# Queries and keys transposed without padding, keys kept twice with one head of each pair zeroed, and the first and last tiles written out in orders of their own

**Trace summary.** One profiled execution on the slowest core, in us unless ns is written; L12 is line 12 of the kernel. 1 busy time (PEld: TensorE's weight loads), 2 busy tenths in 40 slices (PEclk: granted clock), 3 DMA queues, 4 the chain that ended last, 5 costly groups with the idle time before them and its releaser, 6 DMA issues.

```text
span 298.6 us, 7427 instructions
## 1 busy us (share of the span) xinstructions
PE 269.0 (90%) x2500; PEld 203.5 (68%) x2500; DVE 225.9 (76%) x482; ACT 136.5 (46%) x357; POOL 160.6 (54%) x250
## 2 busy tenths in 40 slices
PE   1796886899999999999999999999999999897855
PEld 2444464778777777777787778787878787675633
DVE  2637855897979898988889888888897969785330
ACT  1126171655463646555555554454545563432210
POOL 2053467766668365848493748575664564515000
PEclk9999699999999999999999999999999999999975
DMA  7982100000000000000000000000000000000000
GB/s 201 364 262 76 68 2 0 3 2 18 2 19 2 4 16 3 21 0 20 2 20 2 20 0 20 1 21 3 18 2 19 2 20 0 21 1 20 2 19 18
DMA packets 7869, 9.80 MB, mean 33 GB/s; under 512 B 1556, under 2 KB 6676, under 8 KB 7704
## 3 DMA queue, kind: packets, MB, share of 16 engines
q1 hardware_dynamic: 6472, 7.36, 7.4%
q10 hardware_dynamic: 1360, 1.97, 2.1%
HBM read 7.22 MB, written 2.11 MB: 31 GB/s over the span
## 4 chain that ended last, share of the span: by engine, by line
PE 82%; DVE 7%; ACT 3%; issue 3%; POOL 3%; ACTq 1%; POOLq 0%; DVEq 0%
PE ps L256 40%; PE ps L251 21%; PE ps L338 10%; PE ps L380 5%; PE ps L379 4%; PE ps L265 2%; DVE negm L728 2%; DVE ps L720 2%; DVE shifted L736 1%; POOL down_g L988 1%; ACT h2T L489 1%; PE ps L273 1%; ACT sq L508 1%; POOL t L964 0%; DVE hm L844 0%
## 5 line engine op out<-in xcount | busy, mean ns | idle before, releaser
L560 ACT ACTIVATE expT<-ps 128x512 f32<-128x512 f32 x64 | 38.1, 595 | 42.5 <-PE ps L251 42.5
L971 POOL TENSOR_SCALAR_AFFINE_SELECT prev_p<-expT 128x512 f32<-128x512 f32 x48 | 33.3, 694 | 41.3 <-ACT expT L560 41.3
L256 PE MATMUL ps<-wqkv_s,hT 128*128 128x512 f32 (+1 forms) x128 | 52.4, 536 | 2.1 <-ACT hT L489 2.1
L979 POOL TENSOR_SCALAR_AFFINE_SELECT own_p<-expT 128x512 f32<-128x512 f32 x64 | 41.1, 643 | 10.1 <-ACT expT L560 9.9
L251 PE MATMUL ps<-ident,shifted 128*128 128x128 f32 x256 | 40.3, 281 | 5.4 <-DVE shifted L736 5.1
L736 DVE TENSOR_TENSOR shifted<-ps,negm 128x512 f32<-128x512 f32 x64 | 43.6, 687 | 1.7
L920 POOL TENSOR_TENSOR rs<-ve,pow_s 128x1 f32<-128x1 f32 x32 | 17.5, 546 | 48.9 <-DVE ve L783 32.7
L728 DVE TENSOR_REDUCE negm<-ps 128x8 f32<-128x1024 f32 x32 | 39.2, 1225 | 4.0
L251 PEld LDWEIGHTS ps<-ident,shifted 128*128 128x128 f32 x256 | 30.1, 143 | 14.6 <-issue 7.2
L256 PE MATMUL ps<-up_s,h2T 128*128 128x264 f32 (+1 forms) x128 | 35.6, 403 | 2.9 <-ACT h2T L489 2.8
L256 PEld LDWEIGHTS ps<-wqkv_s,hT 128*128 128x128 f32 x128 | 23.4, 203 | 17.7 <-issue 14.8
(11 more groups left out here) (84 smaller groups left out, 450.0 us busy)
## 6 DMA issues: line engine op xcount, KB each, us to landing
out<-obuf SPq DMA_DIRECT2D x16, 128.0 KB, 1.7
xs<-x SPq DMA_DIRECT2D x3, 512.0 KB, 13.1
wmod_s<-wmod ACTq DMA_DIRECT2D x1, 1024.0 KB, 10.8
gates<-gate_rows SPq DMA_DIRECT2D x1, 1024.0 KB, 4.7
wqkv_s<-wqkv SPq DMA_DIRECT2D x1, 768.0 KB, 7.8
wmod_s<-wmod ACTq DMA_DIRECT2D x1, 512.0 KB, 4.2
up_s<-up_t SPq DMA_DIRECT2D x1, 512.0 KB, 11.5
down_s<-down SPq DMA_DIRECT2D x1, 512.0 KB, 12.5
```

Source lines behind the costliest of these rows:

```text
L256: last = pe.matmul(dst, lhs_t(k), rhs(k), start=(k == 0), stop=(k == parts - 1))
L560: act.activation(expT[:, c, :, :].rearrange("p h q -> p (h q)"), ps[:, bank, :], ACT.Exp).then_inc(a_exp[c], 1)
L971: pool.affine_select(out=prev_p[:, c, :, :], in_=expT[:, c, :, :], compare_op=ALU.is_ge, fill=0.0, base=-1, pattern=[[0, CH], [-1, P]], ch ...
L979: pool.affine_select(out=own_p[:, c, :, :], in_=expT[:, c, :, :], compare_op=ALU.is_ge, fill=0.0, base=0, pattern=[[0, CH], [1, P]], chann ...
```

**Timings so far.**

| | before |
|---|---|
| median of 3 runs | 301.17 us (299.93 to 302.65) |
| the profiled execution | 300.34 us, span 298.6 us |
| TensorE matmuls busy | 269.0 us, 90% |
| VectorE busy | 225.9 us, 76% |
| GpSimd busy | 160.6 us, 54% |
| ScalarE busy | 136.5 us, 46% |
| share of the chain that ended last: TensorE, VectorE, ScalarE, GpSimd | 82%, 7%, 3%, 3% |

**Reference program.**

```python
mod = (silu(c) @ wmod).reshape(4, 6, 1, -1)
sa, ca, ga, sb, cb, gb = (mod[:, i] for i in range(6))   # ga, gb: at least 0.25 from zero
h = layernorm(x) * (1 + ca) + sa
q, k, v = split(h @ Wqkv, 3)             # 16 heads of 16
q, k = rope(rmsnorm(q)), rope(rmsnorm(k))
mask = (q_idx >= k_idx) & (q_idx - k_idx <= 127)
o = softmax(where(mask, q @ k.T / 4, -inf)) @ v
x = x + ga * (o @ Wo)
h = layernorm(x) * (1 + cb) + sb
prob = softmax(h @ Wg.T)                 # 8 experts, the best one chosen
y = (onehot(argmax(prob)) * (h @ A.T)) @ Bw   # rank 64 for each expert
x = x + gb * 4 * max(prob) * y
```

**Change tried.**

- The rotated queries and keys (`rr`) lose their padding. Each 128x128 transpose now holds eight heads instead of four: two for the queries and two for the keys, all into one bank (5).
- A block of 32 rows then holds two heads. `kT` is kept twice, once with the odd head of each pair multiplied by zero and once with the even one (`pair_s`, made from the identity at the start), so that a contraction over 32 rows gives one head's scores. Queries are kept once.
- The shifted scores are transposed into banks 6, 5, 4 and 7 instead of bank 4 each time, and other banks are dealt out anew. What a bank waits for is now given where the instruction is issued. `hT` has two buffers.
- In the choice of the expert, VectorE's negated maximum and comparison become a maximum and a fused compare-and-multiply; ScalarE negates the maximum.
- At the start TensorE runs 14 matmuls on ones whose result nothing reads, the rotation tables are made in four parts, the second modulation is issued later, and its addition of one is in ScalarE's copy.
- On every engine the first three to four and the last four to five tiles are written out one instruction after the other, in orders that differ from the loop's; the loop of the tiles between is reordered too.

```diff
-B_XT = 6
-B_QK = 6
-B_V = 4
-B_KT = 7
-B_QT = 5
-B_T0 = 4
-B_T1 = 4
-B_T2 = 4
-B_T3 = 4
-B_PV = 7
-B_O = 7
-B_ONT = 7
-B_WO = 7
-B_H2 = 7
-B_UP0 = 5
-B_UP1 = 6
-B_HM = 5
-B_DN = 5
+B_XT, B_QK, B_V, B_KQ, B_PV, B_O, B_ONT, B_WO, B_H2, B_UP, B_HM, B_DN = 4, 6, 4, 5, 7, 7, 4, 4, 5, 5, 7, 7
+B_T = (6, 5, 4, 7)
 FOLDS = DC + EC
-FOLD_AFTER = 3
-def live(t):
-    return 0 <= t < TILES
+WARM = 14
...
-def bank_free(eng, *uses):
-    for sems, t in uses:
-        if live(t):
-            for sem in sems:
-                eng.wait_ge(sem, t + 1)
-            return
+def bank_free(eng, after):
+    for sem, t in after:
+        eng.wait_ge(sem, t + 1)
...
-        rr = sb("rr", [P, 2, NH, SLOT])
-        qT = sb("qT", [P, NC, P])
-        kT = sb("kT", [P, NC, JT, P])
+        rr = sb("rr", [P, 2, D])
+        qT = sb("qT", [P, GROUPS, P])
+        kT = sb("kT", [P, PAIR, GROUPS, JT, P])
...
-            def rotated_T(t, i, bank, sem):
+            def rotated_T(t, *after):
                 done(pe, v_rr, t)
-                transposes(ps[:, bank, :], [rr[:, i, CH * c:CH * c + CH, :].rearrange("p h s -> p (h s)")
-                                            for c in range(NC)], sem)
-            def keys_T(t):
-                if live(t):
-                    bank_free(pe, ((v_x1,), t - 2), ((a_onT,), t - 2), ((v_on,), t - 2), ((a_oT,), t - 2), ((a_h2T,), t - 3), ((a_k,), t - 1))
-                    rotated_T(t, 1, B_KT, p_k)
-            def queries_T(t):
-                if live(t):
-                    bank_free(pe, ((a_hm,), t - 3), ((v_hm, a_lsum,), t - 3), ((v_out,), t - 4), ((a_q,), t - 1))
-                    rotated_T(t, 0, B_QT, p_q)
-            def score_group(t, n):
-                if not live(t):
-                    return
+                bank_free(pe, after)
+                transposes(ps[:, B_KQ, :], [rr[:, i, n * P:(n + 1) * P] for i in range(2) for n in range(GROUPS)], p_kq)
+            def score_group(t, n, *after):
                 done(pe, a_k, t)
                 done(pe, a_q, t)
-                if t == 0 and n == 0:
-                    pe.wait_ge(m_cols_s, 2)
-                    pe.wait_ge(m_rows_s, 1)
+                bank_free(pe, after)
                 for c in range(2):
                     done(pe, v_sub[2 * (1 - n) + c], t - 1 + n)
-                for cc in range(2):
+                for cc in range(PAIR):
                     for i in range(CH):
-                        rows, c = slice(SLOT * i, SLOT * i + HD), 2 * n + cc
+                        rows = slice(PROWS * i, PROWS * (i + 1))
                         if t % JT == 0:
-                            dst, keys = scores[:, i, cc, 1, :], kT[rows, c, 0, :]
+                            dst, keys = scores[:, i, cc, 1, :], kT[rows, cc, n, 0, :]
                         else:
                             dst = scores[:, i, cc, :, :].rearrange("p t k -> p (t k)")
-                            keys = kT[rows, c, t % JT - 1:t % JT + 1, :].rearrange("p t k -> p (t k)")
-                        last = pe.matmul(dst, qT[rows, c, :], keys, start=True, stop=True)
+                            keys = kT[rows, cc, n, t % JT - 1:t % JT + 1, :].rearrange("p t k -> p (t k)")
+                        last = pe.matmul(dst, qT[rows, n, :], keys, start=True, stop=True)
                 last.then_inc(p_s[n], 1)
-            def scores_T(t, c, bank):
+            def scores_T(t, c, *after):
                 done(pe, v_sub[c], t)
-                transposes(ps[:, bank, :], [shifted[:, c, i, :] for i in range(CH)], p_sT[c])
...
+            def keep_busy(n):
+                for _ in range(n):
+                    pe.matmul(ps[:, 3, 0:P], ones_f[:, :], ones_f[:, :], start=True, stop=True)
+            pe.wait_ge(c_const, 1)
+            keep_busy(WARM)
+            pe.wait_ge(c_ident, 1)
+            pe.wait_ge(c_zero, 1)
             modulation(0, 0)
-            pe.wait_ge(c_ident, 1)
-            for s in range(TILES + 5):
-                score_group(s - 3, 1)
-                scores_T0(s - 3)
-                hidden_T(s - 5)
-                heads_T(s - 4)
-                queries_keys(s - 1)
-                project_heads(s - 4)
-                queries_T(s - 2)
-                scores_T2(s - 3)
-                keys_T(s - 2)
-                project_down(s - 5)
-                scores_T3(s - 3)
-                x1_T(s - 4)
-                score_group(s - 2, 0)
-                values(s - 1)
-                up_first(s - 4)
-                x_T(s)
-                heads(s - 3, 0)
-                heads(s - 3, 1)
-                up_second(s - 4)
-                scores_T1(s - 2)
-                heads_back(s - 3)
+            x_T(0)
+            queries_keys(0)
+            values(0, (a_hT, 0))
+            gate_rows(1)
+            x_T(1, (a_v, 0))
+            queries_keys(1, (a_qk, 0))
+            rotated_T(0)
+            values(1, (a_hT, 1))
+            score_group(0, 0, (m_cols_s, 0), (m_rows_s, 0))
+            scores_T(0, 1, (a_k, 0), (a_q, 0))
+            score_group(0, 1)
+            scores_T(0, 0, (a_qk, 1))
+            x_T(2, (a_v, 1))
+            modulation(1, 7)
+            rotated_T(1, (a_exp[1], 0))
...
+            for s in range(3, 12):
+                score_group(s, 1)
+                scores_T(s, 0, (v_hm, s - 2))
+                heads_T(s - 1, (a_hT, s + 2))
+                scores_T(s, 1, (v_hm, s - 2), (a_lsum, s - 2))
+                hidden_T(s - 2, (v_on, s - 1))
+                project_heads(s - 1, (a_onT, s - 1))
+                rotated_T(s + 1, (a_exp[1], s))
+                queries_keys(s + 2, (a_exp[0], s))
+                project_down(s - 2, (a_hm, s - 2))
+                scores_T(s, 2, (v_x1, s - 1))
+                score_group(s + 1, 0)
+                x1_T(s - 1, (a_k, s + 1), (a_q, s + 1))
+                scores_T(s, 3, (v_out, s - 2))
+                values(s + 2, (a_exp[2], s))
+                up(s - 1, 0, (a_h2T, s - 1))
+                heads(s, 0, (a_exp[3], s))
+                heads(s, 1)
+                up(s - 1, 1, (a_qk, s + 2))
+                x_T(s + 3, (a_v, s + 2))
+                heads_back(s, (a_oT, s))
...
+            heads_T(15, (a_exp[2], 15))
+            project_heads(15, (a_onT, 15))
+            hidden_T(14, (v_on, 15))
+            project_down(14, (a_hm, 14))
+            x1_T(15, (v_hm, 14), (a_lsum, 14))
+            up(15, 0, (a_h2T, 15))
+            up(15, 1, (v_hm, 14))
+            hidden_T(15, (v_out, 14))
+            project_down(15, (a_hm, 15))
...
             def keys_T(t):
+                if t == 0:
+                    act.wait_ge(c_pair, 2)
                 done(act, p_s[0], t - JT + 1)
                 done(act, p_s[1], t - JT + 1)
-                done(act, p_k, t)
-                act.activation(kT[:, :, t % JT, :], ps[:, B_KT, :].rearrange("p (c k) -> p c k", c=NC),
-                               ACT.Identity).then_inc(a_k, 1)
+                done(act, p_kq, t)
+                for cc in range(PAIR):
+                    last = act.activation(kT[:, cc, :, t % JT, :], ps[:, B_KQ, D:2 * D].rearrange("p (n k) -> p n k", n=GROUPS),
+                                          ACT.Identity, scale=pair_s[:, cc:cc + 1])
+                last.then_inc(a_k, 1)
             def queries_T(t):
-                if not live(t):
-                    return
                 done(act, p_s[0], t - 1)
                 done(act, p_s[1], t - 1)
-                done(act, p_q, t)
-                act.activation(qT[:, :, :].rearrange("p c k -> p (c k)"), ps[:, B_QT, :], ACT.Identity).then_inc(a_q, 1)
+                done(act, p_kq, t)
+                act.activation(qT[:, :, :].rearrange("p n k -> p (n k)"), ps[:, B_KQ, 0:D], ACT.Identity).then_inc(a_q, 1)
...
-                by_head = [a[:, :, :].rearrange("p i (h d) -> p (i h) d", h=NH) for a in (t1, t2)]
-                dve.tensor_tensor(rr[:, :, :, 0:HD].rearrange("p i h d -> p (i h) d"), *by_head, ALU.add).then_inc(v_rr, 1)
+                dve.tensor_tensor(rr[:, :, :], t1[:, :, :], t2[:, :, :], ALU.add).then_inc(v_rr, 1)
...
-                dve.tensor_tensor(score[:, :], ge[:, :], first_s[:, :], ALU.mult).then_inc(v_score, 1)
+                done(dve, v_mx, t)
+                dve.scalar_tensor_tensor(out=score[:, :], in0=ps[:, B_UP, 0:EXPERTS], scalar=mx[:, 0:1], in1=first_s[:, :],
+                                         op0=ALU.is_ge, op1=ALU.mult).then_inc(v_score, 1)
...
+            def pair_masks():
+                dve.wait_ge(c_ident, 1)
+                blocks = ident[:, :].rearrange("p (i c d) -> p i c d", i=CH, c=PAIR)
+                dve.tensor_reduce(evens[:, :], blocks[:, :, 0, :], AX.X, ALU.add).then_inc(c_pair, 1)
+                dve.wait_ge(c_pair, 1)
+                dve.tensor_reduce(pair_s[:, 0:1], evens[:, :], AX.X, ALU.add).then_inc(c_half, 1)
+                dve.wait_ge(c_half, 1)
```

(356 more changed lines are left out.)

750 lines of the change are left out of this document (460 added, 290 removed).

**Effect.** Faster: a run takes 5.9% less time than it did.

| | before | changed |
|---|---|---|
| median | 300.83 us (299.93 to 302.65) | 286.36 us (281.20 to 288.13) |
| ratio to before | | 0.9407, 95% interval 0.927 to 0.9544 |
| the profiled execution | 300.34 us, span 298.6 us | 281.20 us, span 279.5 us |
| TensorE matmuls busy | 269.0 us, 90% | 257.1 us, 92% |
| VectorE, GpSimd, ScalarE busy | 225.9, 160.6, 136.5 us | 220.5, 161.2, 142.2 us |

A forecast was written before the change was run, and what follows sets the result against it. The prediction took TensorE to bound the kernel where the change acts. Its terms, 301.2 - 7.5 - 6 - 3 = 284.7, were rounded to 284 us, with a range of 274 to 293.

The forecast's parts named there:

- TensorE bounds the loop, and transposes removed there are time won: Loop, 60 to 245 us: TensorE busy 184.47 of 185.00 us, so a tile lasts as long as its TensorE instructions.
- Sixteen times four transposes, 7.5 us, all on the path: Every tile: eight query and key transposes become four; four times 16 are 7 to 9.6 us, 7.5 in the sum.
- Contraction over 32 rows instead of 16 at no cost: Score matmuls: same count and columns, contraction grown from 16 to 32 rows, priced at nothing.
- 6 us off the start: Start: idle-time matmuls put ahead, second modulation out of the first tile's way and tighter orders take 6 us off.
- 3 us off the end: End: last projection took 3.77 us at mean clock 0.90, last tile's chain of dependences stays; 3 us off.
- The way to the other side, waits of TensorE on shared banks: Each of 16 tiles: TensorE waits 0.9 us for evictions, costing 14 us; slower by over 1%: chance 0.06.
- the 308 us that was named: Whole kernel: about 308 us if bank waits eat the 7.5 us and the ends win nothing.

**Why the prediction was right, and which of its terms were off.**

The kernel went from 300.8 to 286.4 us; 284 was forecast, with 274 to 293 around it (the terms add up to 284.7, which rounds to 285). The main cause is that TensorE, which is busy over 99.5% of the loop before and after, needs 15.02 us for a tile instead of 15.70, and that the ends are 8 to 12 us shorter. Of the 7.3 us that the tiles between the ends save, four transposes less in each tile are 3.8 to 5.6 us, and the loop's new order, with its banks and its second `hT` buffer, is the rest. The main mechanism was right; that the sum came so near is partly luck, as one term was left out and another did not come to its full size. The points, one by one:

- **TensorE bounds the loop, and transposes removed there are time won: right.** With the four transposes of each tile done twice, the changed kernel needed 15.43 us a tile instead of 15.02; with the unpadded transposes alone the old kernel needed 15.34 instead of 15.70.
- **Sixteen times four transposes, 7.5 us, all on the path: too large in the old order.** The unpadded transposes alone brought 4.9 us (300.9 to 296.05). Done twice in the changed kernel, they cost 7.5 to 9.4 us, part of it at a lower clock. In the 13 tiles of the middle alone they are worth 3.8 and 5.6 us, 0.29 and 0.43 us a tile; four of them take 0.43 us in one tile's timeline. In the old order they win nothing where the scores of a sequence's first tile are made, as TensorE then stands idle for 0.38 us of that stretch, and the start stayed at 66.2 us (66.0 before), with 18.3 us of idle TensorE in it. A price per instruction holds only for the tiles in which its engine has no idle time.
- **Contraction over 32 rows instead of 16 at no cost: right.** The score matmuls over two tiles of keys took 400 ns each before (16x256) and 400 ns in the kernel with the unpadded transposes alone (32x256). The Trainium skill, page TensorE: Matmul & The Clock Gate, Part 3, says that the array is addressed in tiles of 32 by 32 with a position for each instruction; by that rule a block of 32 rows is taken whether 16 or 32 of them are used, and the trace agrees.
- **6 us off the start: the right size, for partly the wrong reason.** The time up to the second score maximum of tile 2 was 3.9 us shorter in an execution of 285.1 us and 7.8 us in one of 281.2 us; TensorE's idle time in it fell from 17.3 us to 12.3 and 11.8 us. The matmuls on ones, from which some of it was hoped, do not show: without them the kernel took 285.5 us, and with them the projections wait 1.90 us for their weights. The order shortens the start: with the first and last tiles run in the loop's order instead of orders of their own, that mark came 7.1 us later than in the changed kernel. TensorE was idle for 3.6 us more, with waits of 5.3 us for the values' bank and 4.4 us for the rotation. The other 3.5 us is longer busy time at a granted clock of 0.85 instead of 0.89, and how much of it the order brings about is open.
- **3 us off the end: the right size, 4.0 us, part of it by the clock.** From the last maximum to the end it was 30.96 us and is 26.95. TensorE's busy time there fell from 20.71 to 18.14 us and its idle time from 10.25 to 8.81 us. Part of the busy time is the clock, granted at 0.82 before and 1.00 after in that stretch: the last projection alone took 1.79 us less. With the last tiles run in the loop's order the stretch took 29.12 us at 0.91; in a kernel in which three groups of each tile also waited for other readers than they had to, it took 28.12 us at 1.00. So at one clock the written-out order is worth about 1.2 us of the 4.0 at most.
- **Left out: the loop's new order, with its banks and its second `hT` buffer.** With the same transposes, the old order needs 15.34 us a tile and the new one 15.02. In the middle of the kernel, 13 tiles, that pair of kernels differs by 3.4 us (197.8 and 194.4), which no term of the sum had. It made up for what the transposes brought less than forecast in the old order, so the sum came out closer than its parts. In the timeline of a tile that is not the first of its sequence the saving is in transposes: the same 34 took 4.20 us in the old order and 4.00 in the new, at the hand-over to the next kind of instruction. The largest saving, 0.87 us, lies where the scores of a sequence's first tile are made. Order, banks and buffer were not tried apart, and why some hand-overs cost 0.1 us more was not tested.
- **The way to the other side, waits of TensorE on shared banks: it did not happen here, but it is real.** The loop's TensorE is idle for 0.7 of 165 us. In the kernel with those other waits a tile took 15.84 us instead of 15.02, and the whole took 307.8 us. That this is close to the 308 us that was named is chance, as its start was also 8 us later than before, for another reason.

Together, in the execution of 285.1 us: 3.9 us at the start, 7.3 us in the middle and 4.0 us at the end, 15.2 us of span. Of the middle the transposes are 3.8 us by the run that adds them to the old kernel and 5.6 us by the run that doubles them in the new one; the rest, 3.4 to 1.7 us, came with the loop's order, banks and buffer.

**What to carry to other kernels.**

In a loop whose engine is busy all the time, price a removed instruction by successive starts in one tile of the timeline, multiply by the tiles of the full loop alone, leave out those in which the engine has idle time, and look at both ends for themselves. The order of instructions on that engine is a term of its own even where it hardly waits, and waits on the wrong reader of a buffer can cost more than the whole gain. At the ends, look for work that stands between the first and the second tile on another engine, such as tables that only a later tile needs.

**What the runs showed of the hardware.**

After TensorE had stood idle for 3.44 us at 25 to 28 us, its clock was granted at the lower level, and when it rose again differed between two executions of one kernel: at 31 us in one and at 39 us in the other. The same work and the same idle time gave 0.97 and 0.50 as the mean clock of the window from 31 to 36 us. The Trainium skill, page TensorE: Matmul & The Clock Gate, section "What's actually happening", has it that "the default state is throttled, and activity releases the throttle", and that where the release falls varies from run to run; the two traces agree, as the clock rose while TensorE was busy, at two different places. In these two executions the same work after the same idle time took 3.6 us more in one than in the other, and that spread the kernel's times. In the trace of the kernel before, the first four projections took 5.46 us, where as many columns took 2.58 us later, although the granted clock of the window from 10 to 20 us reads 1.00: at the very start the durations tell more than that column.
